# A fused decoder loop: the first four tiles enter a tick apart, and products that nobody reads fill TensorE until the experts begin

## The chip, the core and the metric

The kernel runs on one core of one Trainium2 chip. The core has five engines with a queue each: TensorE (PE, matrix products), VectorE (DVE), ScalarE (ACT), GpSimd (POOL) and SyncE (SP, which here starts transfers). An engine takes its instructions in program order and waits on semaphores for the others. The metric is the device time of one execution in microseconds, the median of several runs.

## What is computed

Two layers of a decoder on 32 sequences of 64 tokens with 128 features, each layer attention, cross step and expert step around a residual stream `x`:

```
x = x + L0_attn(layernorm(x))                 # linear attention, 16 heads
x = x + L0_xattn(layernorm(x), ctx)           # softmax attention over ctx
x = x + L0_ffn(layernorm(x))                  # 8 zones, 3 of them per sequence (gelu)
x = x + L1_attn(layernorm(x))                 # causal linear attention, 8 heads
x = x + L1_xattn(layernorm(x), ctx, itok)     # ensemble of 8 experts, gated
x = x + L1_ffn(layernorm(x))                  # 16 experts, 2 per token (silu)
```

The change concerns the last three lines. `L1_attn` on a sequence is `q` times the sum of `k v` over earlier tokens, divided by a root mean square and projected by `Wo`. `L1_xattn` computes `relu(x Win[e]) Wout[e]` for all eight experts and adds them with a gate. All arithmetic is float32.

## The kernel before

The 2048 tokens are 16 tiles of 128, held in SBUF as `X[:, n, :]`. After the zones (`tensor_zones`, `vector_zones` and their like), a fused loop (`tensor_layer`, `vector_layer`, `scalar_layer`, `pool_layer`) takes the tiles through the causal attention and, as soon as four tiles are through, runs the ensemble on groups of four tiles (512 columns).

The loop counts ticks `k`. A tile goes through ten steps, a tick apart, the lag of a step being its distance in ticks from the tile's entry:

- lag 0: moments of the tile on VectorE (`causal_moments`), its inverse root on GpSimd (`norm_root`, L312)
- lag 1: normalising on VectorE (`norm_apply`, L319), transpose on TensorE (`causal_turn`, L326), copy out by ScalarE
- lag 2: three projections (`causal_project`, L1166 to L1168), their copies by ScalarE, the queries spread over quarters on GpSimd (`causal_spread`, L1628)
- lag 3: scores (`causal_score`, L1178), masked by VectorE (`causal_mask`)
- lag 4: the mix with the values (`causal_mix`, L1187), copied and squared by ScalarE
- lag 5: sums of squares (`causal_sum`, L1198), square root on ScalarE, reciprocal on VectorE
- lag 6: the root spread over columns (`causal_spread_root`, L1207), then VectorE's division (`causal_divide`, L1352)
- lag 7: output product (`causal_out`, L1215), added to the stream by VectorE (`causal_stream`, L1357)
- lag 8 and `ENS_LAG` = 9: the next norm and its transpose, for the ensemble

Before, tile `n` enters at tick `2n` (`tile_at` runs a step when `tick - lag` is even), and the ensemble's expert products (`ens_widen`, L1245 to L1247, and `ens_narrow`, L1255) begin at tick `ENS_FROM` = 16, when the first four tiles have passed lag 9; from there on each tick has one expert of one group, and 128 + 1 ticks follow. I call the ticks before that the ramp.

The order of the steps inside a tick is the order of the code of each engine. On TensorE it is projection, score, spread of the root, expert, mix, sum, transpose, `ens_narrow`, output, transpose for the ensemble. VectorE masks before it divides, and adds to the stream near the end of a tick. GpSimd does `norm_root`, `causal_spread`, the second `norm_root`, and then one part of sixteen of the low halves of the ensemble weights (`ens_remainder`, L1634), whose high halves ScalarE rounds (`ens_round`), one part a tick. Several waits stem from PSUM banks: spread, output and sums share bank 6, so that `causal_sum` waits for the divide and for earlier additions to the stream, and `causal_spread_root` for the addition of the tile before.

Of the kernel before, what the change touches and what calls it, by code (L numbers as in the profile page):

```python
# [75 lines left out]
def build(nc, a, out):  # L76
# [4 lines left out]
    with ctx:  # L81
# [849 lines left out]
        def tensor_zones():  # L931
# [5 lines left out]
            for n in range(ZSLOTS + 3):  # L937
                if n < ZSLOTS:
                    zone[n], = zone_numbers(PE, mybir.EngineType.PE, zslot_zone, n, 1, (E0 - 1) * F0)
                    zone_widen(n, zone[n])  # L940
                run(zone_turn, n - 1, ZSLOTS)
                run(lambda n: zone_narrow(n, zone[n]), n - 2, ZSLOTS)
                run(zone_y_turn, n - 3, ZSLOTS)
            for g in range(GROUPS):
                PE.wait_ge(z_added, ZHALVES)
                for t in range(G):
                    n = g * G + t
                    m = PE.transpose(bank[g][:, t * P:(t + 1) * P], YT[:, n * P:(n + 1) * P], ident)
                m.then_inc(z_back, 1)
# [176 lines left out]
        ENS_FROM = 2 * G + ENS_LAG - 1  # L1126
# [15 lines left out]

        def tile_at(tick, lag, step):

            n, odd = divmod(tick - lag, 2)
            if not odd:
                run(step, n)
# [6 lines left out]
        def through(tick):  # L1154

            return max(0, min(T, (tick - ENS_LAG + 1) // 2))
# [34 lines left out]
        def causal_sum(n):  # L1191
# [3 lines left out]
            if n > 1:  # L1195
                PE.wait_ge(streamed1, n - 1)
# [14 lines left out]
        def causal_out(n):  # L1211
            PE.wait_ge(divided1, n + 1)
            PE.wait_ge(rooted1, min(n + 2, T))
# [4 lines left out]
        def ens_turn(n):  # L1218

            g, e = divmod(2 * n + ENS_LAG - ENS_FROM, EX)  # L1220
# [70 lines left out]

        def tensor_layer():
# [8 lines left out]
            for k in range(TICKS):  # L1301
# [4 lines left out]
                tile_at(k, 2, causal_project)  # L1306
                tile_at(k, 3, causal_score)
                tile_at(k, 6, causal_spread_root)
                expert_at(k, ens_widen)
                tile_at(k, 4, causal_mix)  # L1310
                tile_at(k, 5, causal_sum)
                tile_at(k, 1, causal_turn)
                expert_at(k - 1, ens_narrow)
                tile_at(k, 7, causal_out)
# [181 lines left out]
        def vector_layer():  # L1496
# [12 lines left out]
            for k in range(TICKS):  # L1509
# [3 lines left out]
                tile_at(k, ENS_LAG, lambda n: norm_apply(ne, n))  # L1513
                tile_at(k, 3, causal_mask)
                tile_at(k, 6, causal_divide)
# [10 lines left out]
                tile_at(k, 7, causal_stream)  # L1526
# [71 lines left out]
        def scalar_layer():  # L1598
# [6 lines left out]
            for k in range(TICKS):  # L1605
# [3 lines left out]
                run(ens_round, k)  # L1609
# [61 lines left out]
        def pool_layer():  # L1671
            POOL.wait_ge(ens_ld.sem, ens_ld.n)
            POOL.wait_ge(padded.sem, padded.n)
            for k in range(TICKS):
# [4 lines left out]
                run(ens_remainder, k)  # L1679
# [340 lines left out]
```

## Time and profile before

| | |
|---|---|
| median of 3 runs | 751.7 us (751.19 to 753.96) |
| the profiled execution, its own time | 752.62 us |
| its span in the trace | 751.3 us |
| busy: TensorE, VectorE, ScalarE, GpSimd | 635.4, 448.9, 340.1, 285.1 us (85, 60, 45, 38%) |
| TensorE busy, tenths in 40 slices of 18.8 us | `2996899999549999985669999999969699999990` |
| granted TensorE clock, tenths in 40 slices | `9998999999959999996678999999998799999995` |

The digits are read from left to right through the execution: a 9 is 90% or more. The clock digit is a mean; the clock itself has two levels, 1.2 GHz (0.5) and 2.4 GHz (1.0). Slices 18 to 21 (counted from 0; 338 to 413 us) hold the ramp of the fused loop.

### The profile page before, as it was taken

Reading aid. Unit: us, or ns where it says so; the run is one execution under the profiler, and the core shown is the slowest. Engines: PE = TensorE matmul, PEld = TensorE weight load, DVE = VectorE, ACT = ScalarE, POOL = GpSimd, SP = SyncE. Lnnn points to the kernel's source line nnn. Section 1 sums busy time; section 2 is a strip of 40 time slices with the busy share of each in tenths; the row PEclk is TensorE's granted clock in tenths of the full one; section 3 lists DMA queues with packets and bytes.
Section 4 is the critical chain, followed back from the end, with each engine's and each line's share of the span. In section 5 each row is a group of like instructions: output and inputs, shape, how many; then the busy total and the mean of one; then the engine's idle time right before and its main releaser. Section 6 shows DMA issues by size and latency. Waiting matters only on the chain.

```text
span 751.3 us, 20181 instructions
## 1 busy us (share of the span) xinstructions
PE 635.4 (85%) x6495; PEld 497.3 (66%) x6495; DVE 448.9 (60%) x1687; ACT 340.1 (45%) x814; POOL 285.1 (38%) x512
## 2 busy tenths in 40 slices
PE   2996899999549999985669999999969699999990
PEld 1665777777339999973447777878855466666660
DVE  2995799999534444433454545655554666666655
ACT  2553566566316666653334444443324144444440
POOL 2422556646332222213342122150442655555551
PEclk9998999999959999996678999999998799999995
DMA  7580010000099999108910000000011232223325
GB/s 205 146 258 15 19 22 17 22 19 17 2 177 162 196 174 176 29 1 243 387 45 2 2 1 2 3 29 1 29 40 47 64 85 82 81 82 85 85 72 175
DMA packets 84453, 61.94 MB, mean 82 GB/s; under 512 B 21008, under 2 KB 73616, under 8 KB 84224
## 3 DMA queue, kind: packets, MB, share of 16 engines
q1 hardware_dynamic: 80016, 54.15, 32.9%
q0 software_dynamic: 2528, 5.20, 2.0%
q10 hardware_dynamic: 1808, 1.31, 0.6%
q8 instruction: 56, 0.92, 0.5%
q14 instruction: 45, 0.37, 0.2%
HBM read 37.42 MB, written 23.22 MB: 81 GB/s over the span
## 4 chain that ended last, share of the span: by engine, by line
PE 57%; DVE 18%; issue 13%; POOL 5%; ACT 3%; DMA 1%; SPq 1%; DVEq 1%; POOLq 0%; ACTq 0%
PE banks L902 6%; PE banks L1255 6%; PE banks L1716 5%; PE banks L1717 5%; PE banks L1734 5%; PE banks L894 3%; PE banks L1726 3%; DVE top L704 2%; DVE pr L706 2%; DVE tot L716 2%; DVE h L319 2%; PE banks L1245 2%; PE banks L885 2%; POOL routed_rows L1647 2%; PE banks L887 2%
## 5 line engine op out<-in xcount | busy, mean ns | idle before, releaser
L312 POOL TENSOR_TENSOR rstd<-ve,neghalf 128x1 f32<-128x1 f32 x80 | 44.9, 562 | 184.2 <-DVE ve L306 184.1
L1862 POOL DMA_INDIRECT answers<-yn,answer_at x47 | 49.2, 1047 | 64.4 <-DVE yn L1826 62.9
L1370 DVE SCALAR_TENSOR_TENSOR X<-banks,gate,X 128x128 f32<-128x128 f32 x128 | 36.0, 344 | 59.1 <-PE banks L1255 59.1
L1734 PEld LDWEIGHTS banks<-narrow_mem,ghid 128*128 128x128 f32 x376 | 49.8, 195 | 29.9 <-issue 29.9
L1255 PE MATMUL banks<-wpo,ghid 128*128 128x128 f32 x512 | 63.9, 278 | 2.6 <-DVE X L1370 2.6
L1054 DVE TENSOR_TENSOR YT<-YT,banks 128x64 f32 x104 | 23.0, 221 | 70.5 <-PE banks L910 63.1
L1800 DVE TENSOR_TENSOR ghid<-ghid,banks 128x512 f32<-128x512 f32 x47 | 32.3, 687 | 53.7 <-PE banks L1717 53.7
L1255 PEld LDWEIGHTS banks<-wpo,ghid 128*128 128x128 f32 x512 | 60.5, 192 | 5.7 <-issue 2.5
L1582 ACT ACTIVATE ghid<-banks 128x512 f32<-128x512 f32 x64 | 38.3, 598 | 55.3 <-PE banks L1247 52.0
L1088 POOL CAST zx<-HT 128x128 fp32r x104 | 28.7, 300 | 86.8 <-PE banks L887 76.3
L1734 PE MATMUL banks<-narrow_mem,ghid 128*128 x376 | 51.1, 280 | 7.4 <-DVE yn L1818 6.7
L902 PE MATMUL banks<-narrow_mem,zhidT 128*128 x416 | 54.9, 275 | 0.0
L1716 PE MATMUL banks<-w,hT 128*128 x94 | 50.8, 623 | 0.0
L902 PEld LDWEIGHTS banks<-narrow_mem,zhidT 128*128 128x128 f32 x416 | 50.5, 192 | 0.0
L962 ACT ACTIVATE zhidT<-banks 128x512 f32<-128x512 f32 x52 | 31.1, 597 | 42.0 <-PE banks L894 42.0
L1717 PE MATMUL banks<-w,hT 128*128 x94 | 49.5, 609 | 0.0
L326 PE MATMUL banks<-consts,h 128*128 128x128 f32 x80 | 24.7, 333 | 27.0 <-DVE h L319 24.6
L319 DVE TENSOR_SCALAR h<-X,mv,rstd 128x128 f32<-128x128 f32 x80 | 41.2, 533 | 9.5 <-POOL rstd L312 8.6
L1761 ACT ACTIVATE hT<-banks 128x128 f32<-128x128 f32 x47 | 13.1, 278 | 74.1 <-PE banks L1709 74.1
L621 PE MATMUL banks<-hT,wqk 128*128 128x128 f32 x256 | 33.8, 287 | 5.9 <-ACT hT L331 5.8
L774 ACT ACTIVATE pr<-pr 128x512 f32<-128x512 f32 x32 | 20.2, 630 | 40.3 <-DVE pr L706 40.2
L666 PE MATMUL banks<-wvo,ov 64*64 64x128 f32 x1024 | 32.7, 273 | 6.2 <-ACT ov L789 5.1
(276 smaller groups left out, 1628.5 us busy)
## 6 DMA issues: line engine op xcount, KB each, us to landing
routed_rows<-pad_row SPq DMA_DIRECT2D x1, 16576.5 KB, 97.7
w<-in_L_ffn_W SPq DMA_DIRECT2D x2, 4096.0 KB, 26.9
gb<-in_gamma_beta SPq DMA_DIRECT2D x47, 128.0 KB, 3.0
xg<-routed_rows SPq DMA_DIRECT2D x47, 64.5 KB, 2.3
narrow_mem<-in_L_ffn_Wa SPq DMA_DIRECT2D x1, 2048.0 KB, 11.6
wpi<-in_proj_inT SPq DMA_DIRECT2D x1, 1024.0 KB, 18.1
ctxT<-in_ctxT SPq DMA_DIRECT2D x32, 32.0 KB, 2.2
ctxd<-in_ctx SPq DMA_DIRECT2D x32, 32.0 KB, 2.1
```

Of the source, the lines that this page charges most:

```text
L312: POOL.tensor_tensor(z.rstd[n % 2][:], z.ve[n % 2][:], neghalf[:, 0:1], ALU.pow).then_inc(z.root, 1)
L319: DVE.tensor_scalar(z.h_of(n), X[:, n, :], z.mv[n % 2][:, 0:1], z.rstd[n % 2][:, 0:1], ALU.subtract, ALU.mult).then_inc(z.normed, 1)
L621: m = PE.matmul(bank[k][:, j * P:(j + 1) * P], wqk[:, 4 * k + j, :], hT[n % 2][:], start=True, stop=True)
L666: m = PE.matmul(out_sums[(b + g) % 2][b * S:(b + 1) * S, :], ov[n % 2][half, g, j, :], wvo[half, g, j, :], start=(j == 0), stop=(j == JX - 1))
L902: m = PE.matmul(bank[4 + n % 2][:, 0:D], zhidT[n % 2][:, c, :], narrow_mem[:, bass.ds(zone + (E0 * F0 + c * D), D)], start=(c == 0), stop= ...
L1255: m = PE.matmul(narrows[:, j * P:(j + 1) * P], ghid[e % 2][:, c, j * P:(j + 1) * P], wpo[:, e, c, :], start=(c == 0), stop=(c == CX - 1))
L1370: DVE.scalar_tensor_tensor(out=X[:, t, :], in0=narrows[:, j * P:(j + 1) * P], scalar=gate[:, t, e:e + 1], in1=X[:, t, :], op0=ALU.mult, op ...
L1582: ACTE.activation(ghid[n % 2][:, c, :], ups[:, c, :], ACT.Relu).then_inc(e_raised, 1)
L1716: PE.matmul(bank[2 * u][:], hT[u][:], w13[:, 0, bass.ds(e, F1)], start=True, stop=True).then_inc(gate_up, 1)
L1717: PE.matmul(bank[2 * u + 1][:], hT[u][:], w13[:, 1, bass.ds(e, F1)], start=True, stop=True).then_inc(value_up, 1)
L1734: m = PE.matmul(bank[5][:, 0:D], prodT[n % 2][:, c, :], narrow_mem[:, bass.ds(e + c * D, D)], start=(c == 0), stop=(c == C1 - 1))
L1862: POOL.indirect_dma_start(a["answers"], bass.IndirectOffsetOnAxis(ap=answer_at[n % ANSWERS][:, 0:1], axis=0), yn[n % ANSWERS][:], None).th ...
```

## The change

Four edits belong together.

1. Entries: `starts` gives the tick at which a tile enters: 0, 1, 2, 3 and then 5, 7, 9 and so on. `ENS_FROM` goes from 16 to 13, and `TICKS` with it. The counts in the waits of `causal_sum`, `causal_out` and of the routing (`through`) are computed from `starts`.
2. The parts of the weights' rounding are spread as 3, 3, 0, 0, 0, 0, 2, 2, 2, 2, 2 over the first eleven ticks, on ScalarE and on GpSimd.
3. In the ramp TensorE has another order in a tick, with output first, and seven products of the 128x128 identity with itself (`keep_busy`) between the steps, into a PSUM bank that nobody reads then; five more stand at the end of the zones.
4. In the ramp VectorE adds to the stream and divides before it masks.

From tick 13 on the steps are ordered as before, and each tile stands against the experts as before: tile 4 enters eight ticks ahead of the first expert in both, tile 8 with it.

```diff
@@ tensor_zones
+            keep_busy(5, bank[0])
             for g in range(GROUPS):
                 PE.wait_ge(z_added, ZHALVES)
@@ the loop's numbers
-        ENS_FROM = 2 * G + ENS_LAG - 1
+        ENS_FROM = G + ENS_LAG
...
+        starts = [n if n < G else 2 * n - G + 1 for n in range(T)]
+        round_parts = [range(0, 3), range(3, 6)] + G * [()] + [range(6 + 2 * k, 8 + 2 * k) for k in range(5)]
         def tile_at(tick, lag, step):
-            n, odd = divmod(tick - lag, 2)
-            if not odd:
-                run(step, n)
+            if tick - lag in starts:
+                step(starts.index(tick - lag))
+        def outs_before_sum(n):
+            tick = starts[n] + 5
+            return sum(start + 7 < tick + (tick < ENS_FROM) for start in starts)
+        def sums_before_out(n):
+            tick = starts[n] + 7
+            return sum(start + 5 < tick + (tick >= ENS_FROM) for start in starts)
@@ causal_sum
-            if n > 1:
-                PE.wait_ge(streamed1, n - 1)
+            if outs_before_sum(n):
+                PE.wait_ge(streamed1, outs_before_sum(n))
@@ causal_out
-            PE.wait_ge(rooted1, min(n + 2, T))
+            PE.wait_ge(rooted1, sums_before_out(n))
@@ new
+        def keep_busy(count, there=narrows):
+            for _ in range(count):
+                PE.matmul(there[:, 0:P], ident, ident, start=True, stop=True)
@@ tensor_layer, in a tick k < ENS_FROM
+                    tile_at(k, 2, causal_project)
+                    tile_at(k, 7, causal_out)
+                    keep_busy(2)
+                    tile_at(k, 6, causal_spread_root)
+                    tile_at(k, 4, causal_mix)
+                    keep_busy(2)
+                    tile_at(k, 3, causal_score)
+                    tile_at(k, 5, causal_sum)
+                    keep_busy(3)
+                    tile_at(k, 1, causal_turn)
@@ vector_layer
+                if k < ENS_FROM:
+                    tile_at(k, 7, causal_stream)
+                    tile_at(k, 6, causal_divide)
                 tile_at(k, 3, causal_mask)
-                tile_at(k, 6, causal_divide)
+                if k >= ENS_FROM:
+                    tile_at(k, 6, causal_divide)
...
-                tile_at(k, 7, causal_stream)
+                if k >= ENS_FROM:
+                    tile_at(k, 7, causal_stream)
@@ scalar_layer, pool_layer
-                run(ens_round, k)
+                parts_at(k, ens_round)
...
-                run(ens_remainder, k)
+                parts_at(k, ens_remainder)
```

How this moves instructions. First, TensorE at the start of the loop. Before, behind the last two transposes of zone results (L910) and the sixteen that bring them back to tokens (L948), the first tile's transpose (L326) and projections follow at once:

```order
L910 MATMUL banks<-consts,zy 128x128 x2
L948 MATMUL banks<-consts,YT 128x128 x16
L326 MATMUL banks<-consts,h_0 128x128
L1166 MATMUL banks<-hT,wqk 128x128
L1167 MATMUL banks<-hT,wqk 128x128
L1168 MATMUL banks<-wv,hT 128x128
L1178 MATMUL banks<-ghid,kT 64x256 x4
```

Now, on the same engine and in the same place, the new products (L1313) stand on both sides (line numbers have moved: 949 is the old 948, 1184 to 1186 the old 1166 to 1168):

```order
L910 MATMUL banks<-consts,zy 128x128 x2
L1313 MATMUL banks<-consts 128x128 x5
L949 MATMUL banks<-consts,YT 128x128 x16
L1313 MATMUL banks<-consts 128x128 x14
L326 MATMUL banks<-consts,h_0 128x128
L1184 MATMUL banks<-hT,wqk 128x128
L1185 MATMUL banks<-hT,wqk 128x128
L1186 MATMUL banks<-wv,hT 128x128
L1313 MATMUL banks<-consts 128x128 x7
```

The products of ticks 0 and 1, fourteen, come to stand ahead of the first transpose, and those of tick 2 behind the first projection.

Second, TensorE in the middle of the ramp. Before, two ticks of a tile every second tick (L1207 is the spread of the root, L1187 the mix, L1178 the score, L1198 the sum, L1215 the output; the two L326 are the transposes for the next tile and for the ensemble):

```order
L1207 MATMUL banks<-consts,rt_0 32x128 x8
L1187 MATMUL banks<-ghid,v_0 32x64 x16
L1178 MATMUL banks<-ghid,kT 64x256 x4
L1198 MATMUL banks<-o_tok,chosen 128x4 x2
L326 MATMUL banks<-consts,h_1 128x128
L1215 MATMUL banks<-wo,weight 128x128 x2
L326 MATMUL banks<-consts,h_1 128x128
```

Now, ticks 9 and 10 on the same engine (L1225 is the old L1207, L1205 the old L1187, L1233, L1196 and L1216 the old L1215, L1178 and L1198):

```order
L1225 MATMUL banks<-consts,rt_1 32x128 x8
L1205 MATMUL banks<-ghid,v_1 32x64 x16
L1313 MATMUL banks<-consts 128x128 x5
L326 MATMUL banks<-consts,h_0 128x128
L1233 MATMUL banks<-wo,picked 128x128 x2
L1313 MATMUL banks<-consts 128x128 x4
L1196 MATMUL banks<-ghid,kT 64x256 x4
L1216 MATMUL banks<-o_tok,weight 128x4 x2
L1313 MATMUL banks<-consts 128x128 x3
L326 MATMUL banks<-consts,h_0 128x128
L326 MATMUL banks<-consts,h_1 128x128
```

The output came behind the score and the sum and now stands ahead of them, and twelve new products lie between the steps.

## Rows read from the trace of the kernel before

**Rows 1.** Timeline, end of the zones and start of the layer (start us, us, engine, line):

```profile
334.31 0.33 PE L910 MATMUL banks<-consts,zy 128*128 128x128 f32 x1 [0.35 <-ACT zy L968]
...
335.92 1.97 PE L948 MATMUL banks<-consts,YT 128*128 128x128 f32 x16 [1.28 <-DVE YT L1054]
...
340.50 0.10 DVE L1507 COPY next_row<-consts 128x16 f32<-128x16 f32 x1
...
342.58 0.45 PE L326 MATMUL banks<-consts,h 128*128 128x128 f32 x1 [4.69 <-DVE h L319]
...
343.39 0.79 PE L1166 MATMUL banks<-hT,wqk 128*128 128x128 f32 x2 [0.37 <-ACT hT L331]
```

**Rows 2.** Stretches: length, TensorE busy (instructions), granted clock, DMA share, GB/s:

```profile
188.60:202.20 13.60, 8.88 (x172) 1.00 0.01 1
343.00:358.00 15.00, 11.12 (x121) 0.50 1.04 296
359.90:366.10 6.20, 6.06 (x67) 0.50 1.04 391
366.40:369.50 3.10, 0.89 (x11) 1.00 1.04 382
370.00:372.90 2.90, 2.77 (x12) 0.50 1.05 388
```

**Rows 3.** Timeline, TensorE in the ramp and the first expert product:

```profile
380.09 0.64 PE L1166 MATMUL banks<-hT,wqk 128*128 128x128 f32 x2
...
380.52 0.63 PE L1167 MATMUL banks<-hT,wqk 128*128 128x128 f32 x2
...
399.26 0.80 PE L1245 MATMUL banks<-HT,wpi_high 128*128 128x512 f32 x1
```

**Rows 4.** Timeline, TensorE in the first expert ticks, at granted clock 1.00:

```profile
404.56 0.51 PE L1198 MATMUL banks<-o_tok,weight 128*128 128x4 f32 x4
...
405.07 1.95 PE L1255 MATMUL banks<-wpo,ghid 128*128 128x128 f32 x16
...
406.86 0.61 PE L1215 MATMUL banks<-wo,picked 128*128 128x128 f32 x4
...
407.31 0.27 PE L326 MATMUL banks<-consts,h 128*128 128x128 f32 x1
...
407.42 0.39 PE L1166 MATMUL banks<-hT,wqk 128*128 128x128 f32 x2
...
408.60 0.64 PE L1207 MATMUL banks<-consts,rt 128*32 128x128 f32 x16 [0.35 <-DVE X L1357]
...
409.17 0.50 PE L1245 MATMUL banks<-HT,wpi_high 128*128 128x512 f32 x1
...
410.77 0.46 PE L1187 MATMUL banks<-ghid,v 64*32 64x64 f32 x32
...
411.15 2.05 PE L1255 MATMUL banks<-wpo,ghid 128*128 128x128 f32 x16
...
413.14 0.66 PE L1178 MATMUL banks<-ghid,kT 64*64 64x256 f32 x8
...
413.73 0.51 PE L1245 MATMUL banks<-HT,wpi_high 128*128 128x512 f32 x1
```

**Rows 5.** Timeline, VectorE and GpSimd in one two-tick step of the ramp:

```profile
373.67 0.42 DVE L1352 TENSOR_TENSOR weight<-weight,banks 128x256 f32<-128x256 f32 x1 [1.33 <-PE banks L1207]
...
375.30 1.04 POOL L1628 TENSOR_TENSOR ghid<-qT,o_tok 128x512 f32<-128x512 f32 x1
...
375.37 1.05 DVE L319 TENSOR_SCALAR h<-X,mv,rstd 128x128 f32<-128x128 f32 x1
...
376.30 0.55 POOL L312 TENSOR_TENSOR rstd<-ve,neghalf 128x1 f32<-128x1 f32 x1
...
376.81 0.46 POOL L1634 TENSOR_TENSOR wpi_low<-wpi,wpi_high 128x128 fp32r<-128x128 f32 x1
...
376.88 0.47 DVE L319 TENSOR_SCALAR h<-X,mv,rstd 128x128 f32<-128x128 f32 x1 [0.46 <-POOL rstd L312]
```

More of the change, by code:

```diff
@@ L1141, in over_e, with parts_at @@
             return m.unsqueeze(1).to_broadcast([P, G, E1])
+        starts = [n if n < G else 2 * n - G + 1 for n in range(T)]
+        round_parts = [range(0, 3), range(3, 6)] + G * [()] + [range(6 + 2 * k, 8 + 2 * k) for k in range(5)]
         def tile_at(tick, lag, step):
-            n, odd = divmod(tick - lag, 2)
-            if not odd:
-                run(step, n)
+            if tick - lag in starts:
[6 more added lines that the diff above has]
+            return sum(start + 5 < tick + (tick >= ENS_FROM) for start in starts)
+        def parts_at(tick, step):
+            if tick < len(round_parts):
+                for n in round_parts[tick]:
+                    step(n)
         def expert_at(tick, step):
@@ L1154, in through @@
         def through(tick):
-            return max(0, min(T, (tick - ENS_LAG + 1) // 2))
+            return sum(start + ENS_LAG < tick for start in starts)
         def causal_turn(n):
@@ L1218, in ens_turn @@
         def ens_turn(n):
-            g, e = divmod(2 * n + ENS_LAG - ENS_FROM, EX)
+            g, e = divmod(starts[n] + ENS_LAG - ENS_FROM, EX)
             if g > 0:
@@ L1305, in tensor_layer @@
                     route_score(g - 1, k)
[L1306 to L1314, printed above, removed]
+                if k < ENS_FROM:
[9 more added lines that the diff above has]
+                    tile_at(k, 1, causal_turn)
+                else:
+                    tile_at(k, 2, causal_project)
+                    tile_at(k, 3, causal_score)
+                    tile_at(k, 6, causal_spread_root)
+                    expert_at(k, ens_widen)
+                    tile_at(k, 4, causal_mix)
+                    tile_at(k, 5, causal_sum)
+                    tile_at(k, 1, causal_turn)
+                    expert_at(k - 1, ens_narrow)
+                    tile_at(k, 7, causal_out)
                 if middle and e in (2, 3):
@@ L1513, in vector_layer @@
                 tile_at(k, ENS_LAG, lambda n: norm_apply(ne, n))
+                if k < ENS_FROM:
+                    tile_at(k, 7, causal_stream)
+                    tile_at(k, 6, causal_divide)
                 tile_at(k, 3, causal_mask)
-                tile_at(k, 6, causal_divide)
+                if k >= ENS_FROM:
+                    tile_at(k, 6, causal_divide)
                 tile_at(k, 0, causal_moments)
```

## The prediction

> **What bounds the kernel now.** I read the granted clock in the page's slices first (it is in the table ahead): TensorE is at full speed nearly everywhere, and four slices in a row, 338 to 413 us, stand at 0.6 to 0.8. Those slices are the ramp of the fused loop, the ticks in which tiles enter and no expert runs. Then I read TensorE's timeline there and the granted clock of stretches chosen by what TensorE did. The reader should see three things. First, the loop begins at about 340.60 us, when VectorE's last set-up copy ends, the first transpose starts at 342.58 and the first projection at 343.39 [rows 1], and the first expert product at 399.26 [rows 3]: the ramp is 58.7 us, of which 55.9 lie between the first projection and the first expert, for fourteen ticks (2 to 15), 4.0 us a tick. Second, most of it runs at the lower of the two clock levels: 343 to 358 at 0.50 with TensorE busy 74% of the time in pieces, still 0.50 from 359.9 to 366.1 while it works almost without a gap, then 1.00 behind that unbroken work, when there is little left to do (busy 0.89 of 3.1 us), and 0.50 again from 370 on [rows 2]. So the ramp pays twice: TensorE idles while VectorE and GpSimd bring the next tile, and it then works at half rate. Third, a level once high is held by less than full work: from 188.6 to 202.2 TensorE is busy 8.88 of 13.6 us and the clock stays at 1.00 [rows 2].
>
> From the first expert on, the order of every tile against the experts is the same in both kernels (tile n from the fifth on enters at tick 2n-3 and experts begin at 13, against 2n and 16), no weight load stands in the ramp's path, and nothing later is tied to the wall clock. What the ramp gains or loses therefore moves the end.
>
> **The change, part by part.**
>
> *Five products at the end of the zones.* They stand behind the last turn of zone results, in the gap between 334.42 (the last transpose issued, 334.31 + 0.11) and 335.92, where TensorE waits for VectorE's last addition [rows 1]. A product of 128x128 at full clock takes 1.79 us / 8 = 0.224 us (eight of them from 405.07 to 406.86) [rows 4], so five take 1.12 us of a gap of 1.50: nothing on the path. If the clock were low there, 5 x 0.43 = 2.15 us (0.43 is the step from 380.09 to 380.52 [rows 3]) would cost 0.65.
>
> *Fourteen products before the first transpose.* Ticks 0 and 1 have no other TensorE work ahead of the transpose of tile 0, so all 14 run from 340.65 on, when TensorE is released, and the transpose, ready at 342.58 before [rows 1], stands behind them. At full clock they end at 340.65 + 3.14 = 343.79, at half at 340.65 + 5.98 = 346.63. Which? The transposes of the zones end at 337.89, so TensorE has idled 2.76 us. In the trace 2.2 us of idleness (3.10 - 0.89 in the stretch 366.4 to 369.5) were followed by 0.50 from 370 on [rows 2], so I take it that the clock drops during the fourteen, and use the middle: 4.60 us, transpose at 345.25, and first projection 0.81 us behind it as in rows 1, at 346.06. This part alone costs 2.7 us against 343.39.
>
> The Trainium skill ("TensorE: Matmul & The Clock Gate", Part 1) says that the gate runs freely and does not restart with the kernel, so that the number of slow matmuls differs from run to run; no run here shows the spread, and by it the result would lie anywhere from 1.5 us below to 1.4 us above my midpoint.
>
> *Eleven ticks instead of fourteen up to the first expert (2 to 12).* The stages of eight tiles that precede the first expert are the same as before: 8 projections, 7 scores, 6 mixes, 6 sums, 6 spreads of the root, 5 output products, 11 transposes; new are 77 idle products (7 a tick). At full clock, by the steps from start to start [rows 4]: projection 3 x 0.224 = 0.67, score 0.59 (413.14 to 413.73), mix 0.38 (410.77 to 411.15), sum and the transpose behind it 0.51 (404.56 to 405.07), of which the transpose is 0.11 (407.31 to 407.42), so 0.40 for the sum, spread 0.57 (408.60 to 409.17), output 0.45 (406.86 to 407.31). Sum: 8 x 0.67 + 7 x 0.59 + 6 x 0.38 + 6 x 0.40 + 6 x 0.57 + 5 x 0.45 + 11 x 0.11 = 21.1 us of work, and 77 x 0.224 = 17.2 us of idle products: 38.3 us.
>
> To that come the waits that the products don't fill. (a) The transpose is the last of a tick and the projection the first of the next, with ScalarE's copy between. From rows 1 the copy and its two hand-overs take 0.81 - 0.45 = 0.36 us behind the transpose's end; at full clock the transpose lasts 0.27 [rows 4], so 0.63 from start to start, 0.52 beyond its issue. Tiles 1 to 7: 7 x 0.52 = 3.6 us. (b) GpSimd's queue. A new tile's root (0.55), the spread of the queries (1.04) and a later root (0.55) run one behind the other, and the later tile's normalising (0.47) behind those on VectorE: 373.67 to 377.35, and with the addition to the stream (about 0.3) 3.98 us from VectorE's divide on [rows 5]. In ticks 10 and 12 the sum waits for that addition. TensorE's work between is mix 0.38, five products 1.12, transpose 0.11, output 0.45, four products 0.90, score 0.59 = 3.55 us, so it stands about 0.6 us in each: 1.2 us. (c) Smaller ones, followed by the same steps: output behind the square root in tick 8 (0.4), scores behind the copy of the mix in ticks 4 to 6 (0.1 each), three spreads of the root (0.4 together): 1.1 us. Scores don't wait long for the query spread elsewhere: 2.67 us from the divide to the end of the query spread (373.67 to 376.34) [rows 5] stand against 3.8 us of TensorE work that now lies between. In all 38.3 + 3.6 + 1.2 + 1.1 = 44.2 us, 4.0 a tick as before, but three ticks fewer.
>
> *Moves on the other queues.* VectorE adds to the stream and divides ahead of the mask, which takes these two out from behind the score; 0.7 us less in the way of TensorE's spread, counted in (c). The rounding of the ensemble weights is bunched, three parts in each of ticks 0 and 1 (0.46 us a part on GpSimd [rows 5]), under the fourteen products, and two in each of ticks 6 to 10, behind GpSimd's other work in the tick. Where a normalising on VectorE meets GpSimd's spread it takes 1.05 us instead of 0.47 (375.37 beside 375.30; 376.88) [rows 5]. I count nothing for this, since the transpose it feeds stands at the end of the tick; with that cover gone it is 0.58 us a tick.
>
> The Trainium skill ("SBUF — State Buffer", Who interferes with whom) gives a reason: VectorE and GpSimd share a port pair that the first holds for its whole instruction. This trace agrees (1.05 against 0.47 us).
>
> *The first expert.* Its first product took 0.80 us at 399.26, with the clock still low, against 0.50 at 409.17 [rows 3, 4]. For one or two products at that rate 0.3 to 0.6 us; I take 0.6.
>
> The sum: first projection 346.06, plus 44.2, plus 0.4 for a first stretch that may still be at half: first expert at 390.66 against 399.26, 8.6 earlier; with the 0.6, 9.2 us. The profiled execution before took 752.62 us (span 751.3), so 743.4 by its own time; that run lies 0.9 above the median, and from the median 751.7 it is 742.5. I put down 742.8.
>
> **The rivals.**
>
> *A, the clock does not hold (slower).* One mechanism: TensorE's gaps at the hand-overs (a) and (b) leave it at half clock in the new ramp, and the idle products then are dead weight on the path. The work is 38.3 x 0.43/0.224 = 73.5 us, the waits at most 5.9; with the fourteen at half the first projection is at 347.44 and the first expert at 426.8, 27 us later: 779. It decides early: every microsecond of full-clock work that is done at half costs 0.92 more, and the gain of 9.2 us is gone when 10 of the 38.3 us are done so. For it: 0.50 at 74% busy from 343 to 358. Against it: there the level was low already and the work broken by gaps of 1 to 2 us, the longest gap now is 0.6, the fourteen products are unbroken, and the level was held at 65% busy from 188.6 to 202.2 [rows 2]. TensorE would be busy some 86% (38.3 of 44.2). Chance 0.07.
>
> *B, the other engines set the tick (no change).* If each of the ten ticks 3 to 12 pays the 0.58 us of VectorE's collision with GpSimd [rows 5], the ramp is 5.8 us longer, and if the start costs the 1.4 more of the half-clock end, first expert at 397.9: 750. For it: VectorE and GpSimd held the old ramp up, and four tiles now come in four ticks where they came in eight. Against it: a tick has 3.3 to 4 us of TensorE work in front of those results, and collisions hit single ticks. Chance 0.09.
>
> *C, the opening holds the clock.* The gap before the fourteen products leaves the level high: first projection at 344.6 instead of 346.06 and no 0.4 behind it, 741.0. A variant of the forecast, chance 0.16, with no change of sign. That the products would not be issued at all is excluded by the order shown ahead.
>
> **How the numbers follow.** Forecast 0.68 (739.5 to 747, the terms (b) and (c) being off by half and the start by its ends), C 0.16, A 0.07, B 0.09. The range takes in C and the slow side of the forecast and leaves out A and B's far end: 738.5 to 748.5. A difference of 0.5% (3.8 us, to 747.9 and 755.5) is about what a measurement of this kernel can tell from none. Faster by more: forecast and C, 0.84. Within: B, 0.09. Slower: A, 0.07.
>
> **What would show it.** In the profile after: fourteen products ahead of the first transpose, which starts at 343.8 to 346.6; idle products of 0.22 us a piece (0.43 would be A); a granted clock of 1.00 from about 347 to the first expert; that expert at 388 to 392; ticks 9 to 12 in pairs of some 8 us; sums in ticks 10 and 12 that wait for the stream; and from the first expert on the same distances as before, shifted. The prediction is wrong if the clock in the ramp is below 0.9, if TensorE's waits in it add up to over 9 us, or if the stretch from the first expert to the end differs by over 2 us.

## The result, and the profile after

The changed kernel takes 748.21 us (median of 20 runs, 743.19 to 752.82), the kernel before 753.01 (20 runs, 751.19 to 756.01): a ratio of 0.9935, 95% interval 0.9918 to 0.9952. It is faster by 0.65%, 4.8 us. The forecast was 742.8, some 9 us faster. The direction holds, and so does the part of the forecast on the clock; the size is about half, and the part on the ticks saved does not hold.

The profiled execution of the changed kernel took 746.52 us. Its page, span, TensorE busy and granted clock in 40 slices:

```profile
span 745.2 us, 20564 instructions
...
PE   2996899999639999997999999999968799999980
...
PEclk9998999999959999999999999999989799999995
```

The four slices that stood at 6 to 8 before (338 to 413 us) are at 9 now: the ramp runs at full clock. TensorE is busy 645.0 us (87%) instead of 635.4 (85%). The 96 idle products (products that nobody reads), at 0.224 us each, are some 21 us of that; the rest of its work became shorter with the clock.

The opening and the first expert in the timeline (start us, us, engine, line; a product of float32 counts as two records, so x28 are fourteen products, while a transpose counts as one; L1313 is the idle product, L1263 the first expert product):

```profile
334.95 1.28 PE L1313 MATMUL banks<-consts 128*128 128x128 f32 x10
...
336.39 1.97 PE L949 MATMUL banks<-consts,YT 128*128 128x128 f32 x16 [0.16 <-DVE YT L1055]
...
340.87 0.11 DVE L1543 COPY next_row<-consts 128x16 f32<-128x16 f32 x1
...
341.25 3.36 PE L1313 MATMUL banks<-consts 128*128 128x128 f32 x28 [2.89 <-DVE next_row L1543]
...
344.45 0.27 PE L326 MATMUL banks<-consts,h 128*128 128x128 f32 x1
...
345.09 0.49 PE L1184 MATMUL banks<-hT,wqk 128*128 128x128 f32 x2 [0.37 <-ACT hT L331]
...
345.86 1.73 PE L1313 MATMUL banks<-consts 128*128 128x128 f32 x14
...
393.36 0.50 PE L1263 MATMUL banks<-HT,wpi_high 128*128 128x512 f32 x1
```

Against [rows 1]: the five products of the zones end before VectorE's last addition arrives, and the sixteen transposes wait 0.16 us for it. The fourteen run from 341.25 to 344.45 at 0.229 us each, so at full clock; the first transpose stands behind them, 3.6 us behind the start of VectorE's last set-up copy at 340.87, against 2.1 before. The seven of tick 2 take 1.56 us (345.86 to 347.42, where the next transpose starts).

The stretch from that copy's start to the first expert, TensorE alone (length, busy (instructions), granted clock, DMA share, GB/s), before:

```profile
340.50:399.26 58.76, 40.94 (x448) 0.63 0.65 216
```

and after:

```profile
340.87:393.36 52.49, 47.56 (x631) 1.00 0.73 242
```

The stretch is 6.3 us shorter and its clock is 1.00 instead of 0.63. From the first expert to the end of the span the two take 352.0 and 351.8 us. So in these two traces nearly all of the change lies in this stretch, as forecast; but the forecast wanted 50.2 us for it (390.66 - 340.50, from the copy's start), with the first expert at 388 to 392 us, and it stands at 393.36.

The absolute times of this case have to be read with care. In the thirteen traces taken for it the last set-up copy stands anywhere from 337.9 to 343.6 us, though the kernels differ ahead of it by a few idle products alone, and from the first expert to the end it is 349.4 to 354.9. That scatter is as large as the effect. The part ahead of the loop goes with the clock of an earlier stage, which the change doesn't touch: from 50 to 100 us into the span the changed kernel run again (the earliest copy), its first trace, and the kernel with the divide ahead of the normalising (the latest copy) show

```profile
50.00:100.00 50.00, 39.87 (x751) 1.00 0.14 35
50.00:100.00 50.00, 40.26 (x682) 0.93 0.12 31
50.00:100.00 50.00, 41.19 (x651) 0.86 0.12 30
```

with the copy at 337.85, 340.87 and 343.59 us, and all thirteen traces stand in this order: 1.00, then 0.97 (339.1), 0.93 (340.5 and 340.9), 0.90 (341.3 to 342.1), 0.86 (343.1 to 343.6). I compare the stretch from the copy to the first expert between traces, and medians of several runs for the whole. Every kernel but the changed one, the one before among them, has a single trace, so how far the stretch itself scatters is known only from the two traces of the changed kernel (below).

### The profile page after: what moved, and what is told of

Read it like the earlier page. It is cut to its first block, busy times and chain, and to the rows that moved or that the text cites. A ratio compares the mean times of both kernels' runs of the same rounds, so it can differ in the third digit from the quotient of the medians.

```text
span 745.2 us, 20564 instructions
## 1 busy us (share of the span) xinstructions
PE 645.0 (87%) x6687; PEld 509.0 (68%) x6687; DVE 446.9 (60%) x1687; ACT 339.9 (46%) x814; POOL 284.9 (38%) x512
## 4 chain that ended last, share of the span: by engine, by line
PE 56%; DVE 19%; issue 13%; POOL 6%; ACT 3%; DMA 2%; SPq 1%; DVEq 1%; POOLq 0%; ACTq 0%
PE banks L902 6%; PE banks L1273 6%; PE banks L1757 5%; PE banks L1758 5%; PE banks L1775 5%; PE banks L894 3%; PE banks L1767 3%; DVE top L704 2%; DVE pr L706 2%; DVE tot L716 2%; DVE h L319 2%; PE banks L1263 2%; PE banks L885 2%; PE banks L887 2%; POOL routed_rows L1688 2%
## 5 line engine op out<-in xcount | busy, mean ns | idle before, releaser
L1841 DVE TENSOR_TENSOR ghid<-ghid,banks 128x512 f32<-128x512 f32 x47 | 32.3, 687 | 53.6 <-PE banks L1758 53.6
L1758 PE MATMUL banks<-w,hT 128*128 x94 | 49.6, 610 | 0.0
L319 DVE TENSOR_SCALAR h<-X,mv,rstd 128x128 f32<-128x128 f32 x80 | 39.4, 511 | 9.6 <-POOL rstd L312 8.9
L326 PE MATMUL banks<-consts,h 128*128 128x128 f32 x80 | 22.6, 311 | 22.3 <-DVE h L319 19.9
L830 POOL TENSOR_TENSOR pr<-pr,tot 128x512 f32<-128x512 f32 x32 | 32.9, 1048 | 13.2 <-DVE tot L718 13.2
## 6 DMA issues: line engine op xcount, KB each, us to landing
wpi<-in_proj_inT SPq DMA_DIRECT2D x1, 1024.0 KB, 18.3
```

Source lines behind the costliest of these rows:

```text
L319: DVE.tensor_scalar(z.h_of(n), X[:, n, :], z.mv[n % 2][:, 0:1], z.rstd[n % 2][:, 0:1], ALU.subtract, ALU.mult).then_inc(z.normed, 1)
L830: POOL.tensor_tensor(pr[u][:, heads, :], pr[u][:, heads, :], tot[u][:, heads].unsqueeze(2).to_broadcast([P, 8, S]), ALU.mult).then_inc(sha ...
L1758: PE.matmul(bank[2 * u + 1][:], hT[u][:], w13[:, 1, bass.ds(e, F1)], start=True, stop=True).then_inc(value_up, 1)
```

## Experiments

Each experiment is named by its difference; "stretch" is the length from the start of VectorE's last set-up copy to the first expert product, "ramp" that from the first projection to it (before 58.8 and 55.9 us, after 52.5 and 48.3). All but the first are kernels of their own.

**The changed kernel again.** No edit.

> The changed kernel once more, for a second trace and more times beside its variants. Theory 1 (the changed kernel's times scatter, 743 to 753 us, because the clock falls in the opening or the ramp of some executions and not of others): the trace shows either the whole ramp at 1.00 and the first expert at 393 to 394 us, or a stretch at 0.50 and the first expert 2 to 5 us later, and the times scatter over more than 4 us. Theory 2 (the scatter comes from elsewhere): the ramp is at 1.00 with the first expert at 393 to 394 us, whatever the time is.

Median 748.39 us (10 runs, 743.82 to 750.84), ratio 0.9942 (0.9921 to 0.9963). The profiled execution took 743.82, its stretch:

```profile
337.85:391.97 54.12, 47.82 (x630) 1.00 0.71 234
```

The clock is 1.00 throughout, so the low time is no matter of the clock in the ramp: its copy stood at 337.85, 3 us earlier than in the other trace, with the clock of the earlier stage at 1.00 instead of 0.93 (above). The second theory holds for the clock; the first expert, at 391.97, came ahead of its 393 to 394 us with the copy. The stretch is even 1.6 us longer than in the first trace. Step by step the two ramps agree closely up to one place, a spread of the root in tick 8, where the last of sixteen records came late:

```profile
368.77 0.64 PE L1225 MATMUL banks<-consts,rt 128*32 128x128 f32 x15
370.91 0.27 PE L1225 MATMUL banks<-consts,rt 128*32 128x128 f32 x1 [1.50 <-issue]
```

TensorE stood 1.50 us for nothing that the profile shows, and this step took 2.34 us from start to start where the first trace has 0.58, 1.76 more. The expert weights were arriving then at a DMA share of 1.05. The same 1.50 us stand at the same step in one other trace (old order in the late ticks, below), and in none of the other eleven. The DMA records hold a candidate: in these two traces a packet of the instruction queue q8 starts at 368.28 and 373.65 us, 30.4 us behind the copy and 1.1 us ahead of the wait, while the same packet in the changed kernel's first trace starts at 369.70 us, only 28.8 us behind it. Whether TensorE waited for these instructions was not tested, so the cause stays open.

**Entries a tick apart, no idle products.**

```diff
-            keep_busy(5, bank[0])
...
-            for _ in range(count):
+            for _ in range(0):
```

> The changed kernel without any idle product; entries, orders and moves as in it. Theory 1 (products pay through the clock): the clock in the ramp is 0.5 to 0.7, the work in it is 21.1 us x 1.9 = 40 us with some 12 to 14 us of waits, first expert at 396 to 398 us, time 750 to 752. Rival (the entries bring the gain and the products are dead weight): clock as low, but TensorE's waits hide the half rate; ticks 2 to 5 take some 4.4 us, three and a half pairs 8 us each, first expert at 389 to 392 us, time 743 to 746.

Median 754.47 us, ratio 1.0001 (0.9974 to 1.0027): no change that can be told from none. Its stretch:

```profile
341.76:399.21 57.45, 43.31 (x449) 0.58 0.67 220
```

The clock is at 0.58 and the ramp takes 54.6 us instead of 55.9, for three ticks fewer. So at this clock the entries bring 1.3 us by themselves, one trace against one. The first theory holds in the clock; its times (first expert at 396 to 398 us, 750 to 752 us for the whole) were 1 to 4 us too short, with a copy 1.3 us later than in the trace of the kernel before. The rival is out.

**Idle products only.** The kernel before, entries every second tick, with ten products where TensorE waited for the spread of the queries:

```diff
                 tile_at(k, 4, causal_mix)
+                if k < ENS_FROM and k % 2 == 0:
+                    keep_busy(10)
```

> The kernel before with only one thing added: ten idle products behind the mix in each even tick of the ramp, where TensorE stood 2.2 us before the next score. Theory 1 (the clock is what the ramp lacked): clock 1.00 from about 347 us, the ring of two ticks shrinks from 8 to 9 us to 6.1 (2.67 divide to spread, score 0.59, sum 0.45, output 0.45 with 0.3 of waits, transposes 0.2, projection 0.67, spread 0.57, hand-overs 0.2), first expert at 385 to 389 us, 740 to 744 us: faster than the changed kernel though no tile enters earlier. Rival (what counts is that four tiles enter a tick apart): first expert at 396 to 400 us, 750 to 754.

Median 742.52 us, ratio 0.9854 (0.9817 to 0.989): 11 us faster than the kernel before, and faster than the changed kernel, though no tile enters earlier. Its stretch:

```profile
343.05:389.80 46.75, 43.94 (x609) 1.00 0.82 271
```

46.8 us at 1.00. Two of its pairs of ticks (TensorE's idle products, L1295, GpSimd's root and spread, the score; then the next pair's products and score):

```profile
364.28 2.50 PE L1295 MATMUL banks<-consts 128*128 128x128 f32 x20
...
365.15 0.55 POOL L312 TENSOR_TENSOR rstd<-ve,neghalf 128x1 f32<-128x1 f32 x1 [3.97 <-DVE ve L306]
...
365.67 1.04 POOL L1635 TENSOR_TENSOR ghid<-qT,o_tok 128x512 f32<-128x512 f32 x1
...
366.76 0.66 PE L1178 MATMUL banks<-ghid,kT 64*64 64x256 f32 x8
...
370.76 2.50 PE L1295 MATMUL banks<-consts 128*128 128x128 f32 x20
...
373.23 0.66 PE L1178 MATMUL banks<-ghid,kT 64*64 64x256 f32 x8
```

From score to score it is 6.47 us, where the kernel before needed 7.8 to 9.0. The products end about when GpSimd's spread does (365.67 + 1.04 = 366.71; the score at 366.76), so they cost little (some 0.2 us a pair, as the kernel with six shows below). The first theory holds, and the rival is out. Its ring of 6.1 was 0.4 too short, and its first expert (385 to 389, measured 389.8) was missed, with a copy at 343.05 in this trace.

**Four idle products a tick.** The changed kernel with one product less in each of its three groups (behind the output, behind the mix, ahead of the transpose), 33 fewer in ticks 2 to 12:

```diff
-                    keep_busy(2)
+                    keep_busy(2 if k < 2 else 1)
...
-                    keep_busy(2)
+                    keep_busy(2 if k < 2 else 1)
...
-                    keep_busy(3)
+                    keep_busy(3 if k < 2 else 2)
```

> The changed kernel with four instead of seven idle products in each of ticks 2 to 12 (1, 1 and 2), 33 fewer; the fourteen ahead of the first transpose stay. Theory 1 (the products are on the path): 33 x 0.224 = 7.4 us less TensorE work, of which 1 to 3 us come back as waits; clock still 1.00; first expert at 387 to 390 us, 742 to 745 us. Rival (other engines set the ticks): the time goes into waits, first expert at 392 to 394 us, as in the changed kernel. Second rival (the clock needs the seven): a stretch at 0.50 and the first expert later than 394 us.

Median 746.53 us, ratio 0.9926 (0.9896 to 0.9955), not to be told from the changed kernel by its time. The stretch is 50.2 us, 2.3 less than after, with a clock of 0.97: it fell once in the middle of the ramp, in four stretches around that place:

```profile
360.00:364.00 4.00, 2.83 (x64) 1.00 1.02 372
364.00:366.00 2.00, 1.86 (x17) 0.98 1.04 394
366.00:369.30 3.30, 2.90 (x12) 0.50 1.04 377
369.30:372.00 2.70, 2.39 (x59) 1.00 1.04 391
```

So of the 7.4 us of products saved only some 2 stay; the rest came back as waits (TensorE is busy 71% of the first of these stretches) and as 3.3 us at half clock. Each side is right in part: the products are on the path, as the first theory has it, and the clock did not hold throughout, as the second rival has it. The times that they named were not met (first expert at 393.76, with a copy at 343.58), nor the 742 to 745 us.

**Fourteen and six products in the idle-only kernel.** The pair of tick 0 keeps its ten; the second kernel has 6 in the place of 14:

```diff
-                    keep_busy(10)
+                    keep_busy(14 if k else 10)
```

> The kernel before with idle products behind the mix of the even ticks, fourteen instead of ten (ten in tick 0 as before). Theory (what exceeds TensorE's wait lies wholly on the path): four more in each of seven ticks, 28 x 0.224 = 6.3 us later, first projection to first expert 49.8 us against 43.6. Rival (the rest of the ring has room for them): under 46 us.

The stretch with fourteen (one run, 747.96 us):

```profile
341.97:394.74 52.77, 49.94 (x664) 1.00 0.73 240
```

52.8 us, and the ramp is 49.6 instead of 43.6 us: 6.0 us more for 28 products, 0.21 us each. What exceeds TensorE's wait lies wholly on the path.

> The same with six instead of ten (ten in tick 0). Theory 1 (ten just fill the wait for GpSimd's spread, and the clock holds with 0.9 us of idleness in a pair of ticks): first projection to first expert 43.0 to 43.6 us, clock 1.00. Theory 2 (the clock needs the gap closed): a stretch at 0.50, 45 us or more.

With six (one run, 744.22 us) the opening and the ramp:

```profile
341.50:345.30 3.80, 3.73 (x20) 0.57 0.92 257
346.10:388.00 41.90, 35.19 (x531) 1.00 0.81 274
```

and the opening's ten products and a score:

```profile
341.56 3.99 PE L1295 MATMUL banks<-consts 128*128 128x128 f32 x20 [2.86 <-DVE next_row L1514]
...
358.61 0.66 PE L1178 MATMUL banks<-ghid,kT 64*64 64x256 f32 x8 [0.87 <-POOL ghid L1635]
```

The ramp is 42.0 us at clock 1.00, although TensorE waits 0.87 us for the spread in such a pair: shorter than the first theory's range, so the products up to ten did cost some 0.2 us a pair. And here the ten products of tick 0, which took 2.31 us in the kernel with ten, took 3.83 (341.56 to the transpose at 345.39): the clock was at 0.57 in the opening. The code up to there is the same in both, so behind this idle time, 2.86 us in both, the clock falls in some executions and not in others.

**No products in ticks 0 and 1.** The changed kernel without the fourteen:

```diff
-                    keep_busy(2)
+                    keep_busy(2 if k > 1 else 0)
...
-                    keep_busy(2)
+                    keep_busy(2 if k > 1 else 0)
...
-                    keep_busy(3)
+                    keep_busy(3 if k > 1 else 0)
```

> The changed kernel without the fourteen products of ticks 0 and 1; the rest stays. Theory 1 (they cost their time, but they hold the clock through the opening): the first transpose comes 2.1 us after VectorE's last set-up copy instead of 3.6, then the clock falls to 0.50 for some 4 to 7 us of work in which each product costs 0.43, and the first expert comes as late as in the changed kernel or later: 52 to 55 us after the copy, against 52.5. Rival (dead weight): clock 1.00 all along, 50.8 to 51.2 us.

One run, 744.95 us. The end of the gap ahead of the first transpose (in all 4.69 us long), the next work, and the rest:

```profile
339.09:341.10 2.01, 0.00 (x0) 0.95 0.74 196
341.20:346.50 5.30, 4.93 (x22) 0.50 1.06 294
347.20:392.70 45.50, 41.68 (x580) 0.99 0.67 231
```

The first transpose comes 2.1 us behind the copy, as expected; then the clock is 0.50 for at least 5.3 us, and the first expert stands 53.6 us behind the copy against 52.5 with the fourteen. The first theory holds: by one trace of each, they cost 1.5 us and save 2.6.

**The divide ahead of the normalising.** On VectorE in the ramp:

```diff
-                tile_at(k, 1, lambda n: norm_apply(n1, n))
-                tile_at(k, ENS_LAG, lambda n: norm_apply(ne, n))
                 if k < ENS_FROM:
                     tile_at(k, 7, causal_stream)
                     tile_at(k, 6, causal_divide)
+                tile_at(k, 1, lambda n: norm_apply(n1, n))
+                tile_at(k, ENS_LAG, lambda n: norm_apply(ne, n))
```

It follows from these rows of the changed kernel, tick 6 (GpSimd's spread, VectorE's normalising and divide, ScalarE's copy of the mix, TensorE's score):

```profile
361.40 1.04 POOL L1669 TENSOR_TENSOR ghid<-qT,o_tok 128x512 f32<-128x512 f32 x1
...
361.47 1.05 DVE L319 TENSOR_SCALAR h<-X,mv,rstd 128x128 f32<-128x128 f32 x1 [0.55 <-POOL rstd L312]
...
362.45 0.41 DVE L1388 TENSOR_TENSOR weight<-weight,banks 128x256 f32<-128x256 f32 x1
...
362.97 0.38 ACT L1599 ACTIVATE weight<-banks 128x256 f32<-128x256 f32 x1 [2.28 <-DVE weight L1388]
...
363.50 0.66 PE L1196 MATMUL banks<-ghid,kT 64*64 64x256 f32 x8 [0.69 <-ACT weight L1599]
```

The normalising (L319) takes 1.05 us beside GpSimd's spread; the divide (L1388) stands behind it, ScalarE's copy waits for the divide since both use the same buffer, and the score waits 0.69 us for the copy, behind two products.

> The changed kernel with one move on VectorE in the ramp: the addition to the stream and the divide stand ahead of both normalisings. Theory (in the changed kernel the divide of tick 6 stands behind a normalising that takes 1.05 us beside GpSimd, and ScalarE, the score and TensorE wait for it): the wait of 0.95 us between mix and score in tick 6 goes, and the sums' waits of 0.3 us in ticks 10 and 12 too; first projection to first expert 46.7 to 47.5 us instead of 48.3, at clock 1.00. Rival (the wait belongs to GpSimd's chain and comes back at the next step): 48.0 to 48.5 us.

One run, 746.16 us. The stretch:

```profile
343.59:394.72 51.13, 47.47 (x631) 1.00 0.75 248
```

The ramp takes 47.05 us instead of 48.27: 1.2 us gone, within the range, and the profile lists none of the waits of the score at tick 6 and of the sums at ticks 10 and 12 any more. The theory holds, one trace against one.

**The old order in the late ticks.** From tick 10 on the order of steps of the kernel before, ten products in tick 11, none in ticks 10 and 12 (a number `SWITCH = 10` in the place of `ENS_FROM` in the conditions of the order):

> The changed kernel with the order of steps of the kernel before (on TensorE and VectorE) from tick 10 on; of idle products tick 11 has ten behind the mix, ticks 10 and 12 none. Theory (in the late ticks of the ramp the new order and its products are a longer ring, 8.5 and 7.8 us a pair, than the old order at full clock, 6.5 in the kernel with idle products only): first projection to first expert 45.5 to 47 us instead of 48.3; time some 2 us below the changed kernel's. Rival (the ring is the same and only the products fill it): 48 to 48.5 us.

Median 748.64 us (8 runs, 740.65 to 749.8), ratio 0.9918 (0.9884 to 0.9951): by its time not to be told from the changed kernel. The theory's 2 us less are not there. The stretch and, in it, the same late record as above:

```profile
343.24:395.07 51.83, 45.19 (x608) 1.00 0.74 245
```

```profile
376.30 0.27 PE L1226 MATMUL banks<-consts,rt 128*32 128x128 f32 x1 [1.50 <-issue]
```

The ramp is 47.75 us, or 46.0 without the 1.76 us by which this step is longer than in the changed kernel's first trace. Only with these taken out does it lie in the theory's range, so this run decides little.

**Idle products, and twelve more in the gap ahead of the loop.**

```diff
         def tensor_layer():
+            keep_busy(12, bank[4])
             ends(PE, 4)
...
-                    keep_busy(10)
+                    keep_busy(10 if k else 7)
```

> The kernel before with ten idle products in the even ticks of the ramp (seven in tick 0), and twelve more between the zones' last transposes and the loop's start, where TensorE stands idle 2.8 us. Theory 1: the clock never has a reason to fall, the first transpose comes 2.1 us after VectorE's last set-up copy, first expert 46.0 to 46.5 us after it against 46.75 with idle products only and 52.5 in the changed kernel; 741 to 743 us. Rival (the gap's products delay the stage's hand-over, since TensorE's release stands behind them): 47 to 48 us.

Median 741.28 us, ratio 0.983 (0.9792 to 0.9868). The stretch:

```profile
341.87:388.10 46.23, 43.66 (x607) 1.00 0.83 274
```

46.2 us, as the first theory has it, and the gap's products delay nothing (first transpose 2.0 us behind the copy). The times of this kernel and of the one with idle products alone can't be told apart.

**Entries a tick apart, with all that helped.** Twelve in the gap, seven in tick 0, five in ticks 2 to 9, VectorE's divide first, the old order from tick 10 on.

> The changed kernel with all that the earlier runs showed to help: twelve products in the gap ahead of the loop and seven in tick 0, none in tick 1; five instead of seven in ticks 2 to 9; VectorE's divide ahead of the normalisings; the old order from tick 10 on, with ten products in tick 11 only. It asks what entries a tick apart are worth once the clock is up. Theory (little, since the new tiles' chain through GpSimd sets a tick of some 4 us either way): first projection to first expert 42 to 44.5 us against 43.5 with the old entries, first expert 45 to 47 us after VectorE's last set-up copy, 740 to 743 us. Rival (three ticks of 3.1 us are saved, as the tick counts say): 34 to 38 us, 732 to 736 us.

Median 739.74 us (738.9 to 743.12), ratio 0.9849 (0.9823 to 0.9875). The stretch:

```profile
342.06:388.25 46.19, 40.29 (x568) 1.00 0.83 275
```

46.2 us, and the ramp 43.49 against 43.53 with the old entries and the same products in the gap: in this layout the entries bring nothing at full clock, in fourteen ticks or in eleven. One place where their time goes is between a transpose in tick 9 and the score of tick 10:

```profile
376.37 0.27 PE L326 MATMUL banks<-consts,h 128*128 128x128 f32 x1
...
376.49 0.55 POOL L312 TENSOR_TENSOR rstd<-ve,neghalf 128x1 f32<-128x1 f32 x1 [2.72 <-DVE ve L306]
...
377.00 1.04 POOL L1673 TENSOR_TENSOR ghid<-qT,o_tok 128x512 f32<-128x512 f32 x1
...
378.10 0.66 PE L1197 MATMUL banks<-ghid,kT 64*64 64x256 f32 x8 [1.45 <-POOL ghid L1673]
```

The score waits 1.45 us for GpSimd, whose root of the new tile and spread of the last one (0.55 + 1.04) begin only behind VectorE's divide and moments. Theory and rival were 42 to 44.5 and 34 to 38 us: the time is the theory's. Its reason, the chain through GpSimd, is shown at this one place. TensorE is busy 37.95 of the 43.49 us, some 11 of them with the ramp's 50 idle products (at 0.224 each), and these too keep the entries from paying. Every kernel here with entries a tick apart and full clock has products between its steps, so what the entries would bring without them isn't known.

## Why the prediction was right in direction and wrong in size

*What bounds the kernel: right.* The ramp's clock was the matter. With the clock alone (idle products only) the stretch falls from 58.8 to 46.8 us, with the entries alone to 57.5.

*Five products at the zones' end: right.* They cost nothing: behind them TensorE still waits 0.16 us for VectorE.

*The opening: right in kind.* The fourteen were at full clock in both traces (transpose 3.4 to 3.6 us behind the copy's start; I had put 4.75, the middle of the two levels). That the clock can fall in this gap was seen in the kernel with six products a pair and in the one without the fourteen. This is case C of the rivals, in sign with the forecast, and it gave 1.3 us and the 0.4 that I had put for a first stretch at half clock. My ground for the middle, the 0.50 that followed 2.2 us of idleness in rows 2, did not carry over: behind 2.86 to 2.89 us here the clock held in seven of eight traces.

*The ramp: the step that failed.* The term that was too small is the 44.2 us for the eleven ticks from the first projection to the first expert, above all its 77 idle products with the waits behind them: I had 44.2 us, the trace 48.3, the second one 50.0. By steps, from start to start with the waits behind them, forecast and trace of after:

| step | forecast us | measured us |
|---|---|---|
| 77 idle products, 0.224 each, with the waits I named (c), 1.1 | 18.3 | 21.4 |
| 8 projections | 5.4 | 6.2 |
| 11 transposes with ScalarE's copy (a) | 4.9 | 5.1 |
| 7 scores with the wait for the stream (b) | 5.3 | 4.8 |
| 6 sums | 2.4 | 2.7 |
| mixes, spreads, outputs | 8.0 | 8.1 |
| sum | 44.2 | 48.3 |

Three quarters of the miss stand in the first row. The products are split in groups of two to five between steps of other shapes, and such a group takes about 0.09 us more than its records (six records between a score and a transpose 0.77 us, where six of the 28 in a row take 0.69): some 2 us over 24 groups. Then the wait at tick 6, 0.95 us instead of 0.1. I had seen that a normalising takes 1.05 us beside GpSimd's spread and counted nothing, since the transpose it feeds stands late in the tick. The cover was there for the transpose, but the next instruction of the same queue, the divide, has no such cover. That was rival B in its mechanism, at one tick and not at ten; moving the divide took 1.2 us away. In the projections the first of three takes 0.32 us, not 0.22, when TensorE has waited before it. The waits for the stream (b) were too large instead: their own rows give 3.98 - 3.55 = 0.4 us, not the 0.6 put down, and the trace has 0.34 and 0.22.

*The idle products' weight.* I took them as fillers and added their 17.2 us to TensorE's work, which was right to do. What I didn't draw from it is that most of them fill nothing: the kernel before waited 13.8 us for GpSimd's spread in its ramp, once every pair of ticks (its score from 343.39 to 399.26 us: line, count, busy us and mean ns, then the idle time before and what ended it), and ten products there hold the clock.

```profile
L1178 PE MATMUL banks<-ghid,kT 64*64 64x256 f32 x56 | 6.8, 568 | 13.8 <-POOL ghid L1628 13.8
```

What the changed kernel gains by clock, about 12 us by the idle-only kernel, it gives back by half; that this half is the price of products between steps that had no wait is an estimate from the two stretches (46.8 and 52.5 us), since the two kernels differ in entries and order too. Fourteen instead of ten showed the price: 0.21 us each.

*The entries: three ticks are not three ticks' time.* I took 4.0 us a tick from the old ramp and found 44 for eleven ticks by two ways, and took this for agreement. At full clock the old ramp needs 43.6 us for fourteen ticks. So 4.0 us a tick was the old ramp's time at half clock, and no price of a tick that fewer ticks would save. I read the kernel with all that helped so that the chain from a new tile's moments over GpSimd to the score sets the time, whatever the tick's number; that is shown for one wait of 1.45 us, and the rest is not shown.

*The first expert: right.* Its first product took 0.50 us instead of 0.80. From there on nothing changed (352.0 and 351.8 us).

*Rival A* (the clock doesn't hold) was not seen in the changed kernel's two traces; with four products a tick it was, for 3.3 us.

The measured 4.8 us lies between the 6.3 and 4.6 us by which the stretches of the two traces of after are shorter than the one of before. Of the way to my 9 us, the stretch makes 2.3 (52.5 against 50.2: the ramp 4.1 longer, the opening 1.3 and the slow first stretch 0.4 shorter), and the first expert some 0.4. The late record in one of the two traces would make 1.8 more in executions that have it; how many do, and why, stays open.

## What to carry to other kernels

Idle products are worth their place only where the engine waits anyway: find the longest wait of the ring in the trace, fill it at most to its end (in the ramp six products held the clock as ten did, and fourteen cost 6 us), and then measure what earlier entries bring. When a helper's operation is long beside another engine's, look not only at who waits for its result but at what stands behind it in its own queue.

## What the runs showed of the hardware

With TensorE busy 84% of a stretch (35.19 of 41.90 us, six products a pair) and gaps of 0.9 us in it the granted clock stayed at 1.00. With four products a tick it was busy 71% of 4 us and then 93% of 2 us at full clock, fell to 0.50 for 3.3 us, in which it was busy 88%, and rose again behind them. So the busy share of a few microseconds around the place did not tell the two apart.

The clock behind TensorE's idle gap ahead of the loop: where products follow VectorE's copy the gap is 2.86 to 2.89 us long, and in seven of eight traces the clock was at 1.00 behind it, in one (six products a pair) at 0.50: the same ten products took 2.31 us in one execution and 3.83 in another. Without products the first transpose follows a gap of 4.69 us, and in all three traces (before, no products, no products in ticks 0 and 1) the clock behind it was at 0.50. With twelve products in the gap it was at 1.00 in both.

A normalising on VectorE that began 0.07 us behind the start of GpSimd's spread took 1.05 us, and without a spread beside it 0.35 to 0.47 in the changed kernel's ramp. One that began later in a spread ended with it all the same: begun at 370.78 it took 0.53 us, to 371.31, and the spread ended at 371.23; in every such case of that ramp the normalising ended some 0.08 us behind the spread. The Trainium skill ("SBUF — State Buffer", Who interferes with whom) says that the two share a port pair, which the one that issues first holds for its whole instruction; this trace agrees, by these ends.

Far ahead of the changed place, from 50 to 100 us, the granted clock was 0.86 to 1.00 in the thirteen traces, and the lower it was, the later VectorE's last set-up copy stood, 337.9 to 343.6 us.

A record of TensorE came 1.50 us late in two of thirteen traces, at the same step, while weights arrived at a DMA share of 1.05.
